# Four stages without loops on the engines, and experts in units of 384, 384 and 352 rows

### What is the reference?

```
x = x + tanh(g_xattn[0]) * L0_xattn(layernorm(x), ctx)     # stage 1, attend
x = x + tanh(g_ffn[0])   * L0_ffn(layernorm(x))            # routing in stage 1, experts are stage 2
x = x + tanh(g_xattn[1]) * L1_xattn(layernorm(x), ctx)     # stage 3, cross
x = x + tanh(g_ffn[1])   * L1_ffn(layernorm(x))            # stage 4, retrieve

# L0_ffn: N = 3584 tokens, E = 8, cap = 1120, d = 256, I = 512
exp_batches = zeros((E, cap, d)).at[flat_e, pos].set(x[tok], mode='drop')
h = einsum('ecd,edf->ecf', exp_batches, W1)                # W1: 256 x 1024 for each expert
inp, gate = split(h, 2, axis=-1)
h = gelu(inp) * gate
exp_out = einsum('eci,eid->ecd', h, W2)                    # W2: 512 x 256 for each expert
```

### Which lines change?

`pipeline` writes out every step, so that no engine has a loop and every index and every value waited for is a constant. This holds for all four stages; in three of them the steps themselves stay as they were. The experts work in units of 384, 384 and 352 rows, three to an expert and 24 in all, with row tiles of 128 (the last of a unit of 352 has 96). A unit's transposes, up products and down products use two banks, four banks and two banks as before, but the transposes and the down products of one unit now fill both of their banks, and the up products' banks alternate between two column blocks `j` instead of four. The rows of a unit come in and leave with two transfers each instead of one.

```diff
-def pipeline(eng, count, lags, peel, step, period=2):
-    def tiles(n):
-        return [Tile((n - lag) // period, (n - lag) % period, period) if 0 <= n - lag < count else None for lag in lags]
-    for n in range(peel):
-        step(*tiles(n))
-    with eng.Fori(peel // period, count // period) as i:
-        for n in range(period):
-            step(*[Tile(i + (n - lag) // period, (n - lag) % period, period) for lag in lags])
-    for n in range(count, count + max(lags)):
-        step(*tiles(n))
+def pipeline(eng, count, lags, step, period=2):
+    for n in range(count + max(lags)):
+        step(*[Tile((n - lag) // period, (n - lag) % period, period) if 0 <= n - lag < count else None for lag in lags])
...
-CH = 224
-UNITS = E * CAP // CH
-PER = CAP // CH
-RT = CH // T
+SIZES = (384, 384, 352)
+PER = len(SIZES)
+UNITS = E * PER
+RT = 3
...
+        pT = ctx.enter_context(nc.psum_tensor("ebankt", [128, DH, 512], F32))
+        pH = ctx.enter_context(nc.psum_tensor("ebankh", [128, 2, 2, 512], F32))
+        pY = ctx.enter_context(nc.psum_tensor("ebanky", [128, 2, 512], F32))
...
-                sp.dma_start(rows[:, s], unit(disp_v, b)).then_inc(rows_in[s], 16)
+                sp.dma_start(rows[:, s, 0:2], full(disp_v, tile)).then_inc(rows_in[s], 16)
+                sp.dma_start(rows[0:size(tile) - 256, s, 2], rest(disp_v, tile)).then_inc(rows_in[s], 16)
...
-                        act.activation(act_g[:, j % 2, :], pH[j][:, 0:CH], ACT.Gelu).then_inc(g_done, 1)
+                        act.activation(act_g[:, j % 2, 0:n], pH[:, j % 2, 0, 0:n], ACT.Gelu).then_inc(g_done, 1)
...
-                        free(pe, h_done, (up.b - 1) * FT + j + 1)
+                        free(pe, h_done, up.b * FT + j - 1)
                         for g in range(2):
                             for h in range(DH):
                                 col = (g * FT + j) * 128
-                                mm = pe.matmul(pH[j][:, g * CH:(g + 1) * CH], w1_s[:, ws, h, col:col + 128], rowsT[:, s, h, :],
+                                mm = pe.matmul(pH[:, j % 2, g, 0:n], w1_s[:, ws, h, col:col + 128], rowsT[:, s, h, 0:n],
                                                start=h == 0, stop=h == DH - 1)
...
-                    for t in range(RT):
+                    for t, n in tiles_of(down):
                         for j in range(FT):
-                            mm = pe.matmul(pY[s][0:T, t * D:(t + 1) * D], hT[:, s, j, t * T:(t + 1) * T], w2_s[:, ws, j, :],
+                            mm = pe.matmul(pY[0:n, t // 2, t % 2 * D:(t % 2 + 1) * D], hT[:, s, j, t * 128:t * 128 + n], w2_s[:, ws, j, :],
                                            start=j == 0, stop=j == FT - 1)
```

More of the change, by code:

```diff
@@ L219, in attend @@
         spass, gpass = sem("spass"), sem("gpass")
-        PEEL, PERIOD = 8, 4
+        PERIOD = 4
         block = work.enter_context(nc.Block())
@@ L256, in step @@
                     sp.dma_start(at(gate_d, b), gt[:, s, :]).then_inc(meta_out[s], 16)
-            pipeline(sp, B, (0, 4, 6, 7), PEEL, step, PERIOD)
+            pipeline(sp, B, (0, 4, 6, 7), step, PERIOD)
             for s in range(2):
@@ L295, in _ @@
             pool.wait_ge(vset, 1)
-            pipeline(pool, B, (4, 6), PEEL, step, PERIOD)
+            pipeline(pool, B, (4, 6), step, PERIOD)
             for s in range(2):
@@ L372, in step @@
                     values(proj, 1)
-            pipeline(act, B, (0, 1, 3, 4, 5), PEEL, step, PERIOD)
+            pipeline(act, B, (0, 1, 3, 4, 5), step, PERIOD)
         @block.vector
@@ L483, in step @@
                     split(top)
-            pipeline(v, B, (0, 1, 2, 3, 4, 5, 6), PEEL, step, PERIOD)
+            pipeline(v, B, (0, 1, 2, 3, 4, 5, 6), step, PERIOD)
         @block.tensor
@@ L640, in step @@
                     value_projection(proj, 2)
-            pipeline(pe, B, (1, 2, 3, 4, 5), PEEL, step, PERIOD)
+            pipeline(pe, B, (1, 2, 3, 4, 5), step, PERIOD)
         work.close()
         at_rest(nc, signals)
-CH = 224
-UNITS = E * CAP // CH
-PER = CAP // CH
-RT = CH // T
+SIZES = (384, 384, 352)
+PER = len(SIZES)
+UNITS = E * PER
+RT = 3
 FT = FF // 128
@@ L669, in experts @@
         signals = []
+        most = max(SIZES)
         ident = sb("ident_b", [128, 128])
@@ L673, in experts @@
         w2_s = sb("w2_s", [128, 2, FT, D])
[L674 to L680, removed]
+        rows = sb("rows", [128, 2, RT, D])
+        rowsT = sb("rowsT", [128, 2, DH, most])
+        act_g = sb("act_g", [128, 2, most])
+        hT = sb("hT", [128, 2, FT, most])
+        y = sb("y", [128, 2, RT, D])
+        pT = ctx.enter_context(nc.psum_tensor("ebankt", [128, DH, 512], F32))
+        pH = ctx.enter_context(nc.psum_tensor("ebankh", [128, 2, 2, 512], F32))
+        pY = ctx.enter_context(nc.psum_tensor("ebanky", [128, 2, 512], F32))
         id_in, spass, gpass = sem("id_in"), sem("spass_b"), sem("gpass_b")
@@ L688, in experts, with size, tiles_of, full @@
         block = work.enter_context(nc.Block())
[L689 to L693, removed]
+        disp_v = disp_d.rearrange("(e c) d -> e c d", e=E)
+        eout_v = eout_d.rearrange("(e c) d -> e c d", e=E)
+        def size(tile):
+            return SIZES[tile.place % PER]
+        def tiles_of(tile):
+            return [(t, min(128, size(tile) - t * 128)) for t in range(RT)]
+        def full(ap, tile):
+            first = sum(SIZES[:tile.place % PER])
+            return ap[bass.ds(tile.rounds * 2 + tile.place // PER, 1), first:first + 256].rearrange("a (t p) d -> p (a t) d", p=128)
+        def rest(ap, tile):
+            first = sum(SIZES[:tile.place % PER])
+            return ap[bass.ds(tile.rounds * 2 + tile.place // PER, 1), first + 256:first + size(tile)].rearrange("a p d -> p (a d)")
         @block.sync
@@ L705, in step @@
                 if tile.place % PER == 0:
-                    ws = tile.slot(2 * PER) // PER
+                    ws = tile.place // PER
                     expert = tile.rounds * 2 + ws
@@ L711, in step @@
                 need(t_ps, b - 1)
-                sp.dma_start(rows[:, s], unit(disp_v, b)).then_inc(rows_in[s], 16)
-            pipeline(sp, UNITS, (0,), 2 * PER, step, 2 * PER)
+                sp.dma_start(rows[:, s, 0:2], full(disp_v, tile)).then_inc(rows_in[s], 16)
+                sp.dma_start(rows[0:size(tile) - 256, s, 2], rest(disp_v, tile)).then_inc(rows_in[s], 16)
+            pipeline(sp, UNITS, (0,), step, 2 * PER)
         @block.gpsimd
@@ L718, in step @@
             def step(tile):
-                hold(pool, y_done, tile.b + 1, gpass)
+                hold(pool, y_done, 2 * (tile.b + 1), gpass)
                 s = tile.slot(2)
-                pool.dma_start(unit(eout_v, tile.b), y[:, s]).then_inc(y_out[s], 16)
-            pipeline(pool, UNITS, (0,), 2 * PER, step, 2 * PER)
+                pool.dma_start(full(eout_v, tile), y[:, s, 0:2]).then_inc(y_out[s], 16)
+                pool.dma_start(rest(eout_v, tile), y[0:size(tile) - 256, s, 2]).then_inc(y_out[s], 16)
+            pipeline(pool, UNITS, (0,), step, 2 * PER)
             for s in range(2):
-                pool.wait_ge(y_out[s], 16 * (UNITS // 2))
+                pool.wait_ge(y_out[s], 32 * (UNITS // 2))
         @block.scalar
@@ L732, in step @@
                 if up:
+                    n = size(up)
                     for j in range(FT):
@@ L735, in step @@
                         free(act, h_done, up.b * FT + j - 1)
-                        act.activation(act_g[:, j % 2, :], pH[j][:, 0:CH], ACT.Gelu).then_inc(g_done, 1)
-            pipeline(act, UNITS, (0,), 2 * PER, step, 2 * PER)
+                        act.activation(act_g[:, j % 2, 0:n], pH[:, j % 2, 0, 0:n], ACT.Gelu).then_inc(g_done, 1)
+            pipeline(act, UNITS, (0,), step, 2 * PER)
         @block.vector
@@ L743, in step @@
                 if turn:
-                    s = turn.slot(2)
+                    s, n = turn.slot(2), size(turn)
                     v.wait_ge(t_ps, turn.b + 1)
                     free(v, h_ps, (turn.b - 1) * FT)
-                    v.tensor_copy(rowsT[:, s].rearrange("p h c -> p (h c)"), pT[s][:, 0:DH * CH]).then_inc(t_done, 1)
+                    v.tensor_copy(rowsT[:, s, :, 0:n], pT[:, :, 0:n]).then_inc(t_done, 1)
                 if up:
-                    s = up.slot(2)
+                    s, n = up.slot(2), size(up)
                     for j in range(FT):
@@ L752, in step @@
                         free(v, y_ps, up.b - 1)
-                        v.tensor_tensor(hT[:, s, j, :], act_g[:, j % 2, :], pH[j][:, CH:2 * CH], ALU.mult).then_inc(h_done, 1)
+                        v.tensor_tensor(hT[:, s, j, 0:n], act_g[:, j % 2, 0:n], pH[:, j % 2, 1, 0:n], ALU.mult).then_inc(h_done, 1)
                 if down:
-                    s = down.slot(2)
+                    s, last = down.slot(2), size(down) - 256
                     v.wait_ge(y_ps, down.b + 1)
-                    free(v, y_out[s], 16 * down.round(2))
```

(45 more changed lines are left out.)

### What does the profiler show before the change?

The page is one execution under the profiler, slowest core; times in us unless marked ns, Lnnn a source line. Parts: engine busy times, 40 slices in busy tenths (PEclk is TensorE's granted clock), DMA queues, the critical chain, the costliest instruction groups (busy, mean ns, idle before and its releaser), DMA issues. The chain is left out here.

```text
span 2808.9 us, 68884 instructions
## 1 busy us (share of the span) xinstructions
PE 2566.5 (91%) x27206; PEld 2034.1 (72%) x27206; DVE 1719.4 (61%) x5327; ACT 792.3 (28%) x1779; POOL 212.7 (8%) x289
## 2 busy tenths in 40 slices
PE   7998889889679999969999958899999999999999
PEld 4655555555479999848878756688888787878887
DVE  3676666666422222236777735977778777777783
ACT  3434444334211111113333324222222222222210
POOL 1011111111100000022212100000000000000000
PEclk9999999999689999979999979999999999999999
DMA  5122222221122222143333340000000000000000
GB/s 192 38 50 45 45 45 43 43 43 35 27 89 91 69 83 76 36 116 96 98 96 100 90 176 15 2 13 13 10 5 13 14 13 14 13 14 9 9 10 13
DMA packets 112564, 140.69 MB, mean 50 GB/s; under 512 B 25957, under 2 KB 101810, under 8 KB 111010
## 3 DMA queue, kind: packets, MB, share of 16 engines
q1 hardware_dynamic: 101922, 103.65, 13.6%
q0 software_dynamic: 10368, 33.04, 3.9%
HBM read 99.89 MB, written 36.76 MB: 49 GB/s over the span
## 5 line engine op out<-in xcount | busy, mean ns | idle before, releaser
L1519 PE MATMUL dbank<-g,u_s 128*128 128x256 f32 x1792 | 417.7, 388 | 26.0 <-issue 14.3
L1535 PE MATMUL dbank<-xnT_d,dT 128*128 128x256 f32 x1792 | 410.2, 382 | 6.6 <-ACT g L1332 6.6
L1519 PEld LDWEIGHTS dbank<-g,u_s 128*128 128x128 f32 x1792 | 341.6, 193 | 94.7 <-issue 37.3
L1535 PEld LDWEIGHTS dbank<-xnT_d,dT 128*128 128x128 f32 x1792 | 343.5, 192 | 59.3 <-ACT g L1332 7.9
L391 DVE TENSOR_REDUCE mx<-bankse 112x4 f32<-112x1500 f32 x128 | 220.2, 1720 | 202.9 <-PE bankse L501 202.7
L1332 ACT ACTIVATE g<-dbank 128x512 f32<-128x512 f32 x224 | 133.3, 596 | 532.7 <-PE dbank L1535 532.7
L319 ACT ACTIVATE probs<-bankse 125x1792 f32<-125x1792 f32 x96 | 159.8, 1664 | 331.3 <-PE bankse L516 331.3
L785 PE MATMUL ebank<-rowsT,w_s 128*128 128x224 f32 x1280 | 250.6, 354 | 0.1
L785 PEld LDWEIGHTS ebank<-rowsT,w_s 128*128 128x128 f32 x1280 | 240.1, 191 | 0.7 <-issue 0.4
L1484 DVE TENSOR_TENSOR g<-wbank,g 128x512 f32<-128x512 f32 x224 | 144.1, 685 | 103.4 <-PE wbank L1555 96.3
L1555 PEld LDWEIGHTS wbank<-hotw,hotp 64*128 64x128 bf16 x10752 | 141.9, 92 | 41.0 <-issue 34.3
(11 more groups left out here) (240 smaller groups left out, 3785.6 us busy)
## 6 DMA issues: line engine op xcount, KB each, us to landing
ct<-in_ctxT SPq DMA_DIRECT2D x32, 375.0 KB, 3.4
ct_c<-in_ctxT SPq DMA_DIRECT2D x32, 375.0 KB, 3.3
cn<-in_ctx SPq DMA_DIRECT2D x32, 375.0 KB
disp_d<-zeros POOLq DMA_DIRECT2D x8, 1120.0 KB, 16.7
rows<-disp_d SPq DMA_DIRECT2D x40, 224.0 KB, 2.6
eout_d<-y POOLq DMA_DIRECT2D x40, 224.0 KB, 2.8
w_s<-in_w SPq DMA_DIRECT2D x8, 1024.0 KB, 6.3
x_d<-x SPq DMA_DIRECT2D x64, 112.0 KB, 6.4
```

The lines of the kernel that those rows point to most:

```text
L1519: mm = pe.matmul(bU[:, h * 2 * P:(h + 1) * 2 * P], u_s[:, c, h * 128:(h + 1) * 128], g[:, s, c, :], start=c == 0 and h == 0, stop=c == NC ...
L1535: mm = pe.matmul(bD[u][:, cc * 2 * P:(cc + 1) * 2 * P], dT[:, h, c, :], xnT[:, s, h, :], start=h == 0, stop=h == DH - 1)
```

### How long did it take before?

| what | value |
|---|---|
| time, median of three runs | 2808.86 us |
| the profiled execution's own time | 2810.58 us |
| its span | 2808.9 us |
| instructions | 68,884 |
| TensorE matmuls, weight loads (PE, PEld) | 2566.5 us (91%), 2034.1 us (72%) |
| VectorE (DVE), ScalarE (ACT) | 1719.4 us (61%), 792.3 us (28%) |
| instructions fetched by DMA (queues q8 and q14) | 3.51 and 0.49 MB |
| expert stage: gelu (L736), gelu times gate (L753) | 358 ns and 388 ns each, for 224 columns |
| expert stage: weights of one expert landing | 6.3 and 7.1 us after the issue |

### What was expected?

TensorE, busy 91% of the span, was taken to bound the kernel. The sum was 2808.9 - 24 (experts) - 19 (last stage) - 12 (first stage) = 2754 us, with 2730 to 2782 in 8 of 10 cases.

### Did it help?

The edit saved 1.5% of the run time.

The changed kernel takes 2766.95 us (median of four runs, 2761.88 to 2768.62) against 2808.39 us for the kernel before in the same comparison: ratio 0.9845, 95% interval 0.9831 to 0.986, so 41.4 us less. The profiled execution took 2766.85 us, its span is 2765.1 us.

A forecast was written before the change was run, and what follows sets the result against it.

The forecast's parts named there:

- wider units in the expert stage: Expert stage: fewer up and down product instructions, with the same or fewer columns, save together 24 us.
- the loop turns of the last stage: Last stage: TensorE stands still three times, 14.3 us in all; written out, that goes, about 19 us.
- those of the first: First stage: five gaps hold 9.9 us; with slow restarts and part hidden behind VectorE, 12 us taken.
- nothing in the fusion stage: Fusion stage: the profile shows no such gap at loop turns, so no gain was claimed.
- slow restart: Last stage: first product group behind one gap takes 6.41 us instead of 3.65; also counted in the first stage.
- Hidden waits: First stage: part of the 9.9 us of gaps lies hidden behind VectorE; allowed for in the 12 us.
- The price of an up product: Expert stage: 0.87 ns a column falls to 0.84 in 768 wider instructions, about 242 us, 9 us less.
- The term for the down products: Expert stage: 576 down product instructions instead of 640, at 226 ns each; 64 fewer save 14.5 us.
- The way to the other side: Last and first stages: straight code stalls for instructions at every former turn's step, adding 70 us: 2855 us; slower 0.04.
- The argument against it: Whole kernel: instruction queues already moved 4.0 MB, near one fetch for each of 68,884 instructions, so stalls are unlikely.

### Why the time fell by 41 us where 55 were forecast

The forecast was 2754 us, a sum of three terms off the time before: 24 us from wider units in the expert stage, 19 us from the loop turns of the last stage, 12 us from those of the first, and nothing in the fusion stage. Measured were 2766.95 us, 41.4 less.

**The main cause was right: TensorE's jump back at the end of a loop body.** With every step written out and the units left at 224 rows the kernel took 2777.99 us beside 2807.08 for the kernel before, 29 of the 41 us. With TensorE's program alone written out it took 2782.68 us beside the same 2807.08; with TensorE alone keeping its loops, and every other engine without, 2815.08 us beside 2808.50, which is no gain at all. So the gain from the loops needs TensorE's to go. The forecast had the idle time at the jump and a slow restart behind it; it did not say what the restart is. It is the granted clock: behind one jump of the last stage it was at 0.50, the level of 1.2 GHz, and TensorE ran 12 products in 5 us where the changed kernel ran 24 at 1.00, the level of 2.4 GHz.

**The last stage: 19 us forecast, 18.8 measured.** At each of three turns TensorE stood still for 4.6 to 4.9 us, 14.3 us in all, and then ran its first group of 16 products in 6.41, 5.18 and 6.41 us, with the granted clock at 0.50 for most of each. In straight code that place shows 0.91 us, a wait for VectorE, and 3.72 us. That gives 14.3 - 3 x 0.91 = 11.6 us of idle time and 2.7 + 1.5 + 2.7 = 6.9 us of slow restart, 18.5 us. TensorE's program written out alone brought 18.2 us here. With one turn instead of three, 14.8 us were gained. That the size came out so close is luck: the forecast had looked at one restart of 6.41 instead of 3.65 us, and three of these with the 14.3 us make 22.6 us; no step leads from there to 19. It was lower because the second restart was shorter and 0.91 us of each wait stayed.

**The first stage: 12 us forecast, 15.5 measured.** The trace showed 9.9 us of idle time at five jumps, and 12 us was a guess at what the slow restart adds and what hides behind VectorE. Most of the gain came from the five steps with a jump: 24.1 to 25.5 us each beside 21.6 to 22.2 us for their neighbours, 123.3 us together before and 107.4 after. From the first step to the last, the stage became 16.3 to 19.8 us shorter in the three kernels without loops. With TensorE's loops alone written out it became 9.6 us shorter; the rest needs the other engines written out as well, whose jumps hide behind TensorE's as long as it has its own. Hidden waits were expected to make the gain smaller. They were waits that went too.

**The experts: 24 us forecast, 9.8 measured. This is the term that failed.** In the profiled executions the stages gained 43.8 us, 11 less than forecast: 14.2 us are missing here, and the first stage gave 3.5 back. Two things were wrong in the term.

- *The price of an up product.* The forecast divided the busy time of the group, 250.6 us, by its 1,280 instructions of 224 columns, called that 0.87 ns a column and compared it with 0.84 ns, taken from start to start in the last stage. The two are not the same measure: a group's busy time runs on into its neighbours. (The note beside the profile before, that busy time divided by the count leaves the overlap out, does not hold here.) The three groups of the stage add up to 250.6 + 144.5 + 22.6 = 417.7 us, more than TensorE was busy there at all. The line by stretch has it (us, TensorE's busy time and instructions, granted clock, DMA share, GB/s):

```profile
781.00:1197.00 416.00, 398.68 (x2080) 0.98 0.24 75
```

  From start to start an up product of 224 columns took 0.847 ns a column, one of 384 took 0.840. For all of them that is 242.8 and 240.8 us: the 9 us were 2.0 us. With units of 336 and 448 rows but row tiles of 112 the up products were as wide and the stage was 5.7 us longer than with units of 224, not 7 to 9 shorter. The term for the down products was near right: 64 instructions fewer at 216 ns each, from start to start, is 13.8 us, not 14.5. Going back to row tiles of 112 cost 14.8 us.
- *The edges of the stage were left out.* The first up product now starts 13.2 us after the stage's first transfer (9.9 before): the first unit is longer, and its transposes share one buffer with the next unit's. TensorE waits 1.2 us for the copy out of the single output buffer ahead of the last down products. From its last product to the next stage's first transfer it is 9.6 us instead of 8.4.

```profile
774.97 1.51 PE L782 MATMUL ebankt<-ident_b,rows 128*128 128x128 f32 x6 [25.39 <-DMA rows<-disp_d]
777.62 1.52 PE L782 MATMUL ebankt<-ident_b,rows 128*128 128x128 f32 x6 [1.14 <-DVE rowsT L755]
778.93 11.96 PE L794 MATMUL ebankh<-rowsT,w_s 128*128 128x384 f32 x32
...
1156.08 5.42 PE L803 MATMUL ebanky<-w_s,hT 128*128 128x256 f32 x24 [1.21 <-DVE y L767]
```

  In this timeline of the changed kernel the waits in brackets are two of the new ones. The sum then comes out: -2.0 - 13.8 + 3.3 + 1.2 + 1.2 = -10.1 us, beside the 9.8 us by which the stage was measured shorter.

**The fusion stage, the third: nothing forecast, +0.3 us measured.** Its TensorE had shown no gap without a cause, and none went.

**The way to the other side, that straight code would stall for instructions at every step, did not happen.** TensorE shows no idle time without a releaser at the head of the last stage's steps, and in the first stage's the longest is 0.7 us, beside 1.8 to 2.2 us at the jumps before. The argument against it, that the queues moved 4.0 MB already before, held for these two stages, where the written-out code moved no more than the loops had (3.36 beside 3.59 MB); in the other two it moved more (0.76 beside 0.41 MB), also without stalls like those.

### What carries over to other kernels?

Look for idle time that names no releaser at the first instruction of a loop body, with the restart behind it: that is what a loop turn costs, and it counts on the engine that bounds the stage; another engine's turn may lie hidden behind it and only show once it is gone. Look at the clock behind such a gap, and at what the instruction queues moved in the stage: here the turns cost time in the two stages whose loop bodies were moved again. Price instructions from start to start in a timeline, not by a group's busy time over its count; if the groups of a stage add up to more than the engine was busy, the figure is too large by the overlap. Before crediting larger units, count the instructions that really disappear, and take off the longer fill and drain of the stage.

### What did the runs show of the hardware?

A loop turn cost TensorE far more than a branch: 4.80 us from its last instruction to its next at a turn of the last stage, and 2.7 us more in the 16 products behind it. The Trainium skill, page "Advanced Engine Details and Errata", section "Control Flow Timing", gives about 51 ns for a branch that is always taken and about 108 ns for a compare-and-branch. The idle time at that turn is over 40 times the larger of the two, so the branch alone is not its price, and nearly all of it goes when the same steps are written out.

The slow products behind a turn ran at a lower clock. At the three turns of the last stage, where TensorE had stood still for 4.60 to 4.93 us, the granted clock fell to 0.50, the level of 1.2 GHz: from 2191 to 2196 us TensorE ran 12 products, and 24 in 5 us at 1.00, the level of 2.4 GHz, at the same place in the changed kernel. In the first stage TensorE had stood still for 1.79 to 2.24 us at its five turns, and the clock fell at two of them; with bodies of eight steps instead of four it had stood still for 3.25 and 3.31 us, and the clock fell at both turns. In the three kernels without loops it stayed at 1.00 in these steps.

Turns cost time in the two stages where TensorE's instructions were moved again, and next to nothing in the other two. The packets of the instruction queue q8 go with TensorE's program alone. The first column below is the same for the kernel before and for the one in which TensorE alone keeps its loops, the second for the kernel without loops and for the one with TensorE alone written out:

| stage | TensorE with loops | TensorE written out, units of 224 rows |
|---|---|---|
| first | 73 packets, 1.20 MB | 61 packets, 1.00 MB |
| experts | 9 packets, 0.15 MB | 17 packets, 0.28 MB |
| third | 8 packets, 0.13 MB | 22 packets, 0.36 MB |
| last | 124 packets, 2.03 MB | 116 packets, 1.90 MB |

In the first and the last stage the loop moved more than the written-out steps do, so its body was fetched again at its turns. In the experts and the third stage it moved about half and a third, near the share of the steps that stand in the looped program (22 of 42 and 16 of 36), so it was not. By the bytes of the written-out steps a loop body of TensorE is about 125 and 271 KB in the first and last stage, 70 and 45 KB in the experts and the third; these are estimates from 1.00, 1.90, 0.28 and 0.36 MB for 32, 14, 40 and 32 items, with 4, 2, 10 and 4 to a body. That TensorE waits at a turn for this fetch fits all four stages, but is not shown by a run of its own: none took the body of one stage from the one case to the other.

The price of a turn was not one number. Beyond the 0.91 us that straight code waits at that place too, a turn of the last stage cost 5.5 to 6.6 us with bodies of two steps and 3.8 us with bodies of four; in the first stage it was 2 to 3.5 us with bodies of four steps and some 5 us with bodies of eight. The clock is part of these differences; why the idle times differ was not settled.
